# Attention weights stored by quarters and halves, first queries and keys projected by quarters for two chunks at a time

### What is the reference?

```python
# x: (8, 4096, 1024), all f32; heads H=16, DK=DV=64
q = (x @ W_q).reshape(b, t, H, DK)...; k, v likewise with W_k, W_v
def step(carry, qkv):                      # over the 4096 positions
    S_K, C_QV, G = carry
    k_C = einsum('bhk,bhkv->bhv', k_t, C_QV)
    G = G + k_t[..., :, None] * k_C[..., None, :]
    S_K = S_K + k_t[..., :, None] * k_t[..., None, :]
    C_QV = C_QV + q_t[..., :, None] * v_t[..., None, :]
    S_C = einsum('bhkj,bhjv->bhkv', S_K, C_QV)
    o_t = einsum('bhk,bhkv->bhv', q_t, S_C - G)
x = layernorm(x + outs @ W_o)
# feed-forward with ternary weights (round(w / mean|w|)) and 8-bit activations
x = layernorm(x + bitlinear(silu(bitlinear(x, w_gate)) * bitlinear(x, w_up), w_down))
```

### What does the change do?

The host stores W_q and W_k as four column quarters and W_v and W_o as two halves, each with its eight row blocks side by side in one partition row. A load then takes one run of 8 KB (quarter) or 16 KB (half) per partition from HBM, where before it took eight runs of 2 KB. Queries and keys are loaded in quarters, and x transposed for chunks 2 and 3 goes ahead of the second quarter of W_q. The first projections take one quarter for two chunks at once: 16 matmuls of 256 columns in place of 32 of 128. Six of the eight such key blocks now run in i = -2, two in i = -1. ScalarE copies each block out with two copies of 256 columns.

```diff
+FIRST_Q = [(0, 0), (1, 0), (0, 1), (1, 1), (0, 2), (1, 2), (0, 3), (1, 3)]
+FIRST_K = [[(0, 0), (0, 1), (1, 0), (0, 2), (1, 1), (0, 3)], [(1, 2), (1, 3)]]
...
 def k_chunks(i):
-    return [0] if i == -2 else [1, 2, 3] if i == -1 else [i + 2] if 2 <= i < NC - 2 else []
+    return [i + 2] if 2 <= i < NC - 2 else []
...
-            def w_load(dw, sb, dr, halves=(0, 1)):
-
-                for r in halves:
-                    sl = slice(r * 512, (r + 1) * 512)
-                    eng.dma_start(out=sb.ap().rearrange("p (ic c) -> p ic c", ic=8)[:, :, sl],
-                                  in_=dr.rearrange("(ic p) c -> p ic c", p=128)[:, :, sl]
-                                  ).then_inc(dw[r], 16)
+            def w_load(dw, sb, dr, parts):
+
+                n = len(dw)
+                wd = 8 * D // n
+                for r in parts:
+                    eng.dma_start(out=sb[:, r * wd:(r + 1) * wd],
+                                  in_=dr[r * 128:(r + 1) * 128, :]).then_inc(dw[r], 16)
...
             xT_load(0)
-            w_load(d_wq, wq_sb, wq_d)
+            w_load(d_wq, wq_sb, wq_d, (0,))
             xT_load(1)
-            w_load(d_wk, wk_sb, wk_d)
-            w_load(d_wv, wv_sb, wv_d)
+            w_load(d_wq, wq_sb, wq_d, (1, 2, 3))
+            w_load(d_wk, wk_sb, wk_d, range(4))
+            w_load(d_wv, wv_sb, wv_d, range(2))
             for i in range(-2, NC + 1):
                 if i == -2:
-                    w_load(d_wo, wo_sb, wo_d)
+                    w_load(d_wo, wo_sb, wo_d, range(2))
...
+            def proj_4(kind, cp, j, w_sb, dw, done, out_sem, count):
+
+                e.wait_ge(d_xT[cp], 16)
+                e.wait_ge(dw[j], 16)
+                b = take(kind, 4 * cp + j, 0)
+                for pp in range(2):
+                    for ic in range(8):
+                        wo_ = j * 2048 + ic * 256 + pp * 128
+                        mm = eng.matmul(b[:, pp * 256:(pp + 1) * 256], w_sb[:, wo_:wo_ + 128],
+                                        xTb[cp][:, ic * 256:(ic + 1) * 256],
+                                        start=(ic == 0), stop=(ic == 7))
+                mm.then_inc(done, 1)
+                give(kind, 4 * cp + j, 0, out_sem, count)
...
+            def copies_4(kind, cp, j, dst, done, out_sem, count):
+
+                e.wait_ge(done, count)
+                b = pb[BANK[kind, 4 * cp + j, 0]].ap().rearrange("p (pp t) -> p pp t", pp=2)
+                for h in range(2):
+                    to = dst[2 * cp + h][:, j * 256:(j + 1) * 256]
+                    cp_ = eng.copy(to.rearrange("p (pp t) -> p pp t", pp=2),
+                                   b[:, :, h * 128:(h + 1) * 128])
+                cp_.then_inc(out_sem, 1)
...
+                if i == -2:
+                    for m, (cp, j) in enumerate(FIRST_Q):
+                        proj_4("Q4", cp, j, wq_sb, d_wq, t_Q, s_Q, m + 1)
...
+                for m, (cp, j) in enumerate(first_k(i)):
+                    proj_4("K4", cp, j, wk_sb, d_wk, t_K, s_K, m + 1 + 6 * (i + 2))
...
+    def parts(w, n):
+        w = np.asarray(w, dtype=np.float32).reshape(8, 128, n, D // n)
+        return np.ascontiguousarray(w.transpose(2, 1, 0, 3)).reshape(n * 128, 8 * D // n)
+
+    wq, wk = parts(L0_attn_W_q, 4), parts(L0_attn_W_k, 4)
+    wv, wo = parts(L0_attn_W_v, 2), parts(L0_attn_W_o, 2)
```

More of the change, by code:

```diff
@@ L84, in on_act, with q_done, k_done, first_k @@
     return u % 3 == 2
+FIRST_Q = [(0, 0), (1, 0), (0, 1), (1, 1), (0, 2), (1, 2), (0, 3), (1, 3)]
+FIRST_K = [[(0, 0), (0, 1), (1, 0), (0, 2), (1, 1), (0, 3)], [(1, 2), (1, 3)]]
+def q_done(c):
+    return (7, 7, 8, 8)[c] if c < 4 else 2 * c + 2
+def k_done(c):
+    return (6, 6, 8, 8)[c] if c < 4 else 2 * c + 2
+def first_k(i):
+    return FIRST_K[i + 2] if i < 0 else []
 def q_chunks(i):
-    return [0, 1, 2, 3] if i == -2 else [i + 2] if 2 <= i < NC - 2 else []
+    return [i + 2] if 2 <= i < NC - 2 else []
 def k_chunks(i):
-    return [0] if i == -2 else [1, 2, 3] if i == -1 else [i + 2] if 2 <= i < NC - 2 else []
+    return [i + 2] if 2 <= i < NC - 2 else []
 def bank_table():
@@ L109, in bank_table @@
             use("sum", 0, 1)
+        for cp, j in FIRST_Q if i == -2 else []:
+            use("Q4", 4 * cp + j, 1)
         for c in q_chunks(i):
@@ L112, in bank_table @@
         use("B", i + 1, 4)
+        for cp, j in first_k(i):
+            use("K4", 4 * cp + j, 1)
         for c in k_chunks(i):
@@ L139, in build_program @@
     xT_d = nc.dram_tensor("xT", [NP * 128, 2 * D], F32, kind="ExternalInput").ap()
[L140 to L143, removed]
+    wq_d = nc.dram_tensor("wq", [4 * 128, 2 * D], F32, kind="ExternalInput").ap()
+    wk_d = nc.dram_tensor("wk", [4 * 128, 2 * D], F32, kind="ExternalInput").ap()
+    wv_d = nc.dram_tensor("wv", [2 * 128, 4 * D], F32, kind="ExternalInput").ap()
+    wo_d = nc.dram_tensor("wo", [2 * 128, 4 * D], F32, kind="ExternalInput").ap()
     wg_d = nc.dram_tensor("wg", [D, INNER], F32, kind="ExternalInput").ap()
@@ L168, in build_program @@
         d_trium, d_ident = sem("d_trium"), sem("d_ident")
-        d_wq, d_wk, d_wv, d_wo = sems("d_wq", 2), sems("d_wk", 2), sems("d_wv", 2), sems("d_wo", 2)
+        d_wq, d_wk, d_wv, d_wo = sems("d_wq", 4), sems("d_wk", 4), sems("d_wv", 2), sems("d_wo", 2)
         d_xT = sems("d_xT", 2)
@@ L507, in gpsimd @@
             e = Lane(eng)
-            def w_load(dw, sb, dr, halves=(0, 1)):
-                for r in halves:
-                    sl = slice(r * 512, (r + 1) * 512)
-                    eng.dma_start(out=sb.ap().rearrange("p (ic c) -> p ic c", ic=8)[:, :, sl],
-                                  in_=dr.rearrange("(ic p) c -> p ic c", p=128)[:, :, sl]
-                                  ).then_inc(dw[r], 16)
+            def w_load(dw, sb, dr, parts):
[4 more added lines that the diff above has]
+                                  in_=dr[r * 128:(r + 1) * 128, :]).then_inc(dw[r], 16)
             def xT_load(cp):
-                e.wait_ge(t_Q, 4 * (cp - 1))
-                e.wait_ge(t_K, 4 * (cp - 1))
-                e.wait_ge(t_V, 4 * (cp - 1))
+                if cp >= 2:
+                    e.wait_ge(t_Q, q_done(2 * cp - 3))
+                    e.wait_ge(t_K, k_done(2 * cp - 3))
+                    e.wait_ge(t_V, 4 * (cp - 1))
                 eng.dma_start(out=xTb[cp % 2][:], in_=xT_d[cp * 128:(cp + 1) * 128, :]
@@ L668, in proj_T @@
                     b = take(kind, c, r)
-                    e.wait_ge(dw[r], 16)
                     for pp in range(4):
@@ L672, in proj_T @@
                         for ic in range(8):
+                            wo_ = p // 2 * 2048 + ic * 256 + p % 2 * 128
                             mm = eng.matmul(b[:, pp * 128:(pp + 1) * 128],
-                                            w_sb[:, ic * D + p * 128:ic * D + (p + 1) * 128],
+                                            w_sb[:, wo_:wo_ + 128],
                                             xTb[c // 2 % 2][:, ic * 256 + xo:ic * 256 + xo + 128],
@@ L686, in v_proj @@
                         mm = eng.matmul(b[:], xTb[c // 2 % 2][:, ic * 256 + xo:ic * 256 + xo + 128],
-                                        wv_sb[:, ic * D + r * 512:ic * D + r * 512 + 512],
+                                        wv_sb[:, r * 4096 + ic * 512:r * 4096 + ic * 512 + 512],
                                         start=(ic == 0), stop=(ic == 7))
@@ L694, in k_T @@
                 b = take("kt", c, 0).ap().bitcast(BF16)
-                e.wait_ge(s_K, 2 * c + 2)
+                e.wait_ge(s_K, k_done(c))
                 for p in range(8):
@@ L787, in wo @@
                         mm = eng.matmul(b[:], oT[:, p * 128:(p + 1) * 128],
-                                        wo_sb[:, p * D + r * 512:p * D + r * 512 + 512],
+                                        wo_sb[:, r * 4096 + p * 512:r * 4096 + p * 512 + 512],
                                         start=(p == 0), stop=(p == 7))
@@ L973, in tensor @@
                 if nxt:
-                    e.wait_ge(s_Q, 2 * i + 4)
-                    e.wait_ge(s_K, 2 * i + 4)
+                    e.wait_ge(s_Q, q_done(i + 1))
+                    e.wait_ge(s_K, k_done(i + 1))
                     scores("B", i + 1, k_c[i + 1], t_B, v_B)
+                for m, (cp, j) in enumerate(first_k(i)):
+                    proj_4("K4", cp, j, wk_sb, d_wk, t_K, s_K, m + 1 + 6 * (i + 2))
                 for c in k_chunks(i):
@@ L1541, in scalar @@
                 cur, nxt, far = i >= 0, 0 <= i + 1 < NC, i + 2 < NC
+                if i == -2:
+                    for m, (cp, j) in enumerate(FIRST_Q):
+                        copies_4("Q4", cp, j, q_c, t_Q, s_Q, m + 1)
                 for c in q_chunks(i):
@@ L1547, in scalar @@
                     pump(i, True)
+                for m, (cp, j) in enumerate(first_k(i)):
+                    copies_4("K4", cp, j, k_c, t_K, s_K, m + 1 + 6 * (i + 2))
                 for c in k_chunks(i):
-                    if i >= 0:
```

(10 more changed lines are left out.)

### What did one profiled run look like?

The page is one execution under the profiler, slowest core; times in us unless marked ns, Lnnn a source line. Parts: engine busy times, 40 slices in busy tenths (PEclk is TensorE's granted clock), DMA queues, the critical chain, the costliest instruction groups (busy, mean ns, idle before and its releaser), DMA issues.

```text
span 1946.1 us, 40448 instructions; the slowest of 8 cores (1927.9 to 1946.1 us)
## 1 busy us (share of the span) xinstructions
PE 1874.4 (96%) x14882; PEld 1025.9 (53%) x14882; DVE 1211.4 (62%) x1838; ACT 945.4 (49%) x1261; POOL 378.3 (19%) x476
## 2 busy tenths in 40 slices
PE   5899998999999889999999999999999999999997
PEld 5576776767776534444444444444444444444443
DVE  0465756878887768965655655656556556556553
ACT  1566676677777533343443444435334434444340
POOL 2011111332221174211110211211111112112110
PEclk9899999999999889999999999999999999999999
DMA  9989998688776533346366365364562652644636
GB/s 147 257 246 290 251 282 246 203 245 259 230 214 185 173 103 78 82 135 152 95 166 134 84 161 133 107 162 111 139 152 91 170 132 86 162 123 116 152 79 191
DMA packets 246145, 317.38 MB, mean 163 GB/s; under 512 B 176960, under 2 KB 185280, under 8 KB 241856
## 3 DMA queue, kind: packets, MB, share of 16 engines
q1 hardware_dynamic: 210720, 192.62, 37.9%
q0 software_dynamic: 34944, 121.65, 23.8%
q10 hardware_dynamic: 288, 0.52, 0.1%
HBM read 251.82 MB, written 37.75 MB: 149 GB/s over the span
## 4 chain that ended last, share of the span: by engine, by line
PE 91%; DMA 4%; DVE 2%; issue 2%; ACT 0%; SPq 0%; POOL 0%; DVEq 0%; POOLq 0%; ACTq 0%
PE pb L857 25%; PE pb L949 16%; PE pb L673 11%; PE pS L857 8%; PE pb L686 5%; PE pb L787 5%; PE pb L797 3%; PE pD L949 3%; PE pS L949 3%; PE pD L857 2%; DMA wk_sb<-wk 2%; PE pb L720 2%; PE pb L916 1%; PE pb L763 1%; DMA s1x<-s_hbm 1%
## 5 line engine op out<-in xcount | busy, mean ns | idle before, releaser
L949 PE MATMUL pb<-ring,hqT 128*128 128x512 fp8e4 x1408 | 391.0, 379 | 0.0
L609 POOL TENSOR_TENSOR ht<-ht,hq 128x512 f32<-128x512 f32 x112 | 141.7, 1265 | 476.9 <-ACT hq L1515 476.9
L857 PE MATMUL pb<-wgs,xA 128*128 128x512 fp8e4 x896 | 230.0, 379 | 0.0
L949 PEld LDWEIGHTS pb<-ring,hqT 128*128 128x128 f16 x1408 | 137.7, 98 | 166.9 <-issue 3.1
L1536 ACT ACTIVATE ht<-ht,cons,qm 128x1024 f32<-128x1024 f32 x128 | 148.5, 1230 | 97.1 <-DVE qm L1228 90.6
L1173 DVE TENSOR_TENSOR ht<-pb,ht 128x512 f32<-128x512 f32 x128 | 88.3, 691 | 141.7 <-ACT ht L1496 98.1
L857 PE MATMUL pb<-wus,xS 128*128 128x512 fp8e4 x672 | 172.5, 379 | 0.0
L1496 ACT ACTIVATE ht<-pb,cons,xsc 128x512 f32<-128x512 f32 x128 | 99.4, 777 | 140.1 <-PE pb L857 103.2
L1236 DVE TENSOR_SCALAR hq<-ht 128x1024 f16<-128x1024 f32 x128 | 87.6, 696 | 121.1 <-DMA hqT<-hq 90.3
L1208 DVE TENSOR_REDUCE amp<-ht 128x1 f32<-128x1024 f32 x128 | 154.9, 1210 | 2.1 <-issue 0.2
L673 PE MATMUL pb<-xTb,wq_sb 128*128 128x128 bf16 x2048 | 125.6, 225 | 20.5 <-DMA wq_sb<-wq 18.6
(11 more groups left out here) (183 smaller groups left out, 3133.2 us busy)
## 6 DMA issues: line engine op xcount, KB each, us to landing
ring<-w_hbm SPq DMA_DIRECT2D x124, 512.0 KB, 4.8
x_c<-x SPq DMA_DIRECT2D x32, 512.0 KB, 8.0
s_hbm<-x_c SPq DMA_DIRECT2D x32, 512.0 KB, 6.6
s1x<-s_hbm SPq DMA_DIRECT2D x32, 512.0 KB, 3.9
r2t<-s_hbm SPq DMA_DIRECT2D x32, 512.0 KB, 5.1
y<-r2t SPq DMA_DIRECT2D x30, 512.0 KB, 2.7
wgs<-wg POOLq DMA_DIRECT2D x12, 1024.0 KB, 20.0
p0in<-wu POOLq DMA_DIRECT2D x24, 512.0 KB, 6.5
```

The lines of the kernel that those rows point to most:

```text
L609: eng.tensor_tensor(hsl, hsl, gsc[p % 2], ALU.mult).then_inc(p_m1, 1)
L857: mm = eng.matmul(bank[:], xo[:, x0 + ic * 128:x0 + (ic + 1) * 128], wsb[:, w0 + ic * step:w0 + ic * step + 512], start=first and ic == 0, ...
L949: mm = eng.matmul(bk[r][:], hqT[k][:, kt * 128:(kt + 1) * 128], ring[l % 4][:, wo_:wo_ + 512], start=(kt == 0), stop=(kt == 31))
```

### How fast was the old version?

| | |
|---|---|
| time, median of 3 runs | 1948.65 us (1945.7 to 1949.04) |
| profiled execution | 1947.69 us, span of its slowest core 1946.1 us |
| PE busy | 1874.4 us, 96% of the span |
| DVE, ACT, POOL busy | 62%, 49%, 19% |
| chain that ended last | PE 91%, DMA 4%, DVE 2%, issue 2% |
| wk_sb<-wk on that chain | 2% |

### What did the forecast say?

The prediction took W_o's load to bound the first product with W_o, and so the start of PE's later work. 0.4 us of slack plus 1.5 us for fewer packets made about 2 us: 1946.8 us, 1941.5 to 1950.5 in 8 of 10 cases.

### What happened to the run time?

About level: a run takes 0.39% less time than it did.

The change took the kernel from 1948.5 to 1940.26 us (medians of six runs each). One of the six was slow for either kernel (2166.6 and 2203.91 us), and the ratio, 0.9961 with a 95% interval of 0.9946 to 0.9976, goes by the other five. So the kernel is faster by 0.4%, about 7.6 us by that ratio.

The account below looks back on a forecast made before the run.

Parts of the forecast that it names:

- the load of W_o bounds this point: First product with W_o, at 72.33 us: PE arrives only 0.4 us behind the load, so earlier projections alone save 0.4 us.
- the change moves PE's own work up by some 7 us: Projections ahead of the first product with W_o: keys done some 7 us earlier, all turning into waiting unless the queue is faster.
- long runs gain nothing per byte: Weight loads: a 4 KB packet takes 0.45 us, four times a small one, so long runs gain nothing per byte.
- the same bytes stand ahead of W_o: Queue of weight loads before W_o: same bytes ahead, so only a faster queue helps; 1.5 us allowed for fewer packets.
- The faster case: Long runs a fifth faster: W_o lands before 62 us, full 7 us appear, about 1941.5 us; faster by over 0.2%: 0.29.
- The slower case: Before 72 us PE waits more, its clock drops, some 5 us of half-speed matmuls are added: 1953 us; slower: 0.11.
- the term for the load: Load of W_o's second half: 1.5 us allowed from fewer packets, out of the 63 us.

### Why was the prediction wrong?

The main cause of the measured 7.6 us: two things that ended at the same point, the first product with W_o, both moved by 6 to 7 us. W_o landed at 65.1 us in place of 72.4 (means of eight cores), and PE came to it at 67.2 in place of 73.5. The parts of the change, put in one after the other, show it. All times are in us and means of eight cores; chunks count from 0:

| kernel | W_o landed | first product with W_v | first with W_o | that of chunk 2 | that of chunk 29 | time, ratio to before |
|---|---|---|---|---|---|---|
| before | 72.4 | 55.3 | 73.5 | 110.9 | 642.3 | 1 |
| new order of projections, all loads as before (but for the place of one load of x transposed) | 70.85 | 50.5 | 71.05 | 109.9 | 639.9 | 0.9984 (0.9958 to 1.0011) |
| and W_q, W_k in quarters of long runs | 68.9 | 47.15 | 69.1 | 107.9 | 638.3 | 0.9992 (0.9977 to 1.0008) |
| and W_v, W_o in long runs: the full change | 65.1 | 47.3 | 67.2 | 104.4 | 634.5 | 0.9961 (0.9946 to 0.9976) |
| old order, all four weights in halves of long runs | 68.0 | 55.4 | 73.35 | 110.5 | 640.7 | 1.0004 (0.9990 to 1.0017) |

In the second and third rows PE begins 0.2 us after W_o has landed: it waits for the load. In the last row W_o is there 5.3 us before PE: PE is late by its own work. Neither side alone brings more than a part of the gain. How large that part is, the times say only roughly: the interval of the second row overlaps that of the full change, and at chunk 29 its lead was 2.4 of 7.9 us.

- **That the load of W_o bounds this point, PE being only 0.4 us behind it: right.** The mean of the cores has PE 1.1 us behind. With the new order and the old loads PE had to wait for W_o on all eight cores.
- **That the change moves PE's own work up by some 7 us: right in its size.** The first products with W_v began 8.1 us earlier, 47.3 for 55.3 us. With the new order and the old loads it was 4.8 us; the rest came with the quarters of W_q and W_k.
- **That long runs gain nothing per byte: wrong, but by little.** It was worked out from 52 packets of 4 KB within 6 us of one core, which gave 0.45 us each, four times a packet of 1 KB. In the kernel after, 533 of them took 106.0% of 16 engines in 12 us, 0.38 us each. What it brings depends on the stretch (the weights' queue, means of eight cores): over 14 to 26 us it wrote 165 GB/s before and 168 after, over 26 to 38 us 157 and 173. W_k's landing came 2.0 us earlier, and 1.0 of that was there with the old short runs and the new order. On core 0 in 26 to 38 us, before and then after:

```profile
q0 software_dynamic: 1896, 1.91, 116.4%
```

```profile
q0 software_dynamic: 533, 2.08, 106.0%
```

  As the loads cast from f32, 173 GB/s written are 346 read. The Trainium skill, "DMA: Bandwidth & Descriptors", section "Where 436 GB/s comes from", puts the HBM side of one core at about 358 GB/s; this trace stays below that over 26 to 38 us, where the weights load alone.
- **That the same bytes stand ahead of W_o, so that only the queue's own speed counts, for which 1.5 us were allowed: the step that failed most.** The load gave 7.3 us. The step left out what runs beside the queue: three loads of x, 1.5 MB, on another queue, start when W_v has landed. Before, in 12 us beside them on core 0, the weights' queue moved 1.07 MB for x's 1.57; after, 1.72 for 0.59. From W_v's landing to W_o's it took 19.1 us before and 15.0 after: 4.1 of W_o's 7.3 us. Two runs show that this is the sharing. With the loads of before and the new order, holding back two of the three loads of x brought W_o in 4.1 us earlier without any long run. In the kernel after, W_v and W_o put back into short runs made W_o 3.75 us later, 3.4 of them behind W_v's landing, where x runs beside; in the stretch before it, with the queue alone, W_v took as long in either form (12.6 and 12.8 us). The rest of the 7.3 us stands in the table: 1.6 with the new order, for a reason that no run shows, and 2.0 with the quarters.
- **The faster case, W_o in before 62 us and 7 us gained: right in its size, wrong in its condition.** It asked for loads a fifth faster. W_o landed at 65.1 us, and that was enough, because PE itself needed until 67.2. The condition asked for faster long runs, and the largest part of what W_o gained came from the sharing with x.
- **The slower case, waits that lower PE's clock: the effect is real, but it came where W_o was late, not with the full change.** With the new order and the old loads, one core waited 2.3 us for W_o, its granted clock fell from 1.00 to 0.66 over 5 us, and the product with W_o took 5.0 us where it takes 3.55 at full clock. With the full change no core waits there. Its granted clock is lower than before in some stretches (0.87 for 1.00 over 50 to 60 us) and higher in others (0.94 for 0.73 over 80 to 90 us), and over 40 to 110 us it is 0.93 for 0.94, means of the cores.

The time came out 6.5 us under the forecast of 1946.8, as the term for the load was 1.5 us in place of 7.3. That the gain equals the 7 us named for the faster case is in part luck: that case asked for a faster queue, which the runs show to a small degree only.

Some things stay open. With two loads of x held back, the new order and the old loads, W_o landed at 66.8 us and PE was 4.2 us ahead of the kernel before at chunk 2 and 4.7 at chunk 29, yet the time was 1.0000 (0.9988 to 1.0011) of before. Its lead of 3.2 us at chunk 2 over the same kernel without the held loads was gone at chunk 30, where PE waited 5.7 us on average for the first transposed feed-forward input against 3.0; so microseconds won in the attention part are not safe until that point, though the full change kept them (7.9 us at chunk 29, 7.3 at chunk 30). How the 4.1 us of that kernel would turn into time without this loss isn't known, nor what sets the wait. Two more kernels would have closed gaps and were not run: the quarters with the old order, and the long runs with x held back.

### What carries over to other kernels?

Where a load and the engine that waits for it arrive together, a change to either looks worthless alone: estimate the pair. For the load, count not only the bytes ahead of it in its own queue but also the transfers that other queues start in the same stretch; the queue with the larger packets moved more of the bytes here. A rate read from one stretch need not hold in the next: the same two kernels differed by 2% over one 12 us and by 10% over the next.

### What did the runs show of the hardware?

- Two kernels with packets of 1 KB and the same bytes were not equal: with the weights stored in blocks of 512 columns, rows lying one after the other, W_k, W_v and W_o landed at 40.9, 55.9 and 77.5 us; with rows of 1024 columns, read by halves, and the same order of projections at 38.4, 52.1 and 70.85 us. W_q and W_k came in quarters in the first and in halves in the second. The cause was not tried.
- How two queues share depends on their packets. Beside x in 4 KB packets, in 12 us, the weights' queue moved 1.03 to 1.14 MB in packets of 1 KB (x 1.53 to 1.57) and 1.65 to 1.71 MB in packets of 8 KB (x 0.58 to 0.60), each a mean of eight cores, over four and two kernels.
- Alone, the length of a run mattered little: over 14 to 26 us the quarters of 8 KB runs wrote 168 GB/s, the halves of 16 KB runs 164, the old runs of 2 KB 165; over 26 to 38 us 173, 158 and 157. The 2 MB of W_v behind quarters of W_k took 12.6 us in runs of 2 KB and 12.8 in runs of 16 KB.
- A wait of 2.3 us on PE cost about 1.5 us more in slower matmuls behind it (5.0 against 3.55 us for the sixteen of a product with W_o). Over eight cores the first product with W_o and what follows it up to the second took 19.6 us after such waits and 17.8 to 18.1 without.
